# Ten fields looked up and sixteen gathered, with the projection's operands exchanged

### What is the reference?

```python
dense_out = jnp.maximum(dense_x @ w1 + b1, 0.0) @ w2 + b2
emb = jax.vmap(lambda t, idx: t[idx], in_axes=(0, 1), out_axes=1)(tables, sparse_x)
interaction = jnp.concatenate([emb.reshape(emb.shape[0], -1), dense_out], axis=1)
logits = jnp.maximum(interaction @ tw1 + tb1, 0.0) @ tw2 + tb2      # tw1: 1728 x 16
return jax.nn.sigmoid(logits)
```

### Which lines change?

One more field is looked up (ten tables, 130 steps in place of 117) and one fewer gathered (sixteen fields, 256 indirect DMAs, 32 chunks). In a whole step's projection the operands change places: `w_bd` (64 columns) is the weight, the turned table (128 columns) is streamed, and the two blocks b go to partitions 0 to 63 and 64 to 127 of the result. `take` then transposes in blocks of 32 x 32 where it copied. The last group of a table is projected as before. A key is one 16-bit integer made with one exclusive or, where it was the product of two f16 digits. The first keys go through PSUM with four matmuls and not eight. 54 matmuls on a tile of ones stand ahead of TensorE's work. All eight chunks of the last group of rows are added after the last step, three of them turned earlier.

```diff
-    LOOKED_UP = 9
+    LOOKED_UP = 10
-    TURNED = 3
+    TURNED = 5
@@ project
-                rows = SUB if g == WHOLE else P
                 if g == WHOLE:
                     turned = tableT[:, j % TURNED_TABLES, 0:GROUP_BLOCKS * D].rearrange("p (b d n) -> p d b n", d=DBLKS, b=GROUP_BLOCKS)
+                    for b in range(GROUP_BLOCKS):
+                        for d in range(DBLKS):
+                            last = pe.matmul(projected_ps[j % 2][0:SUB, b * UNITS:(b + 1) * UNITS], turned[:, d, b, :],
+                                             w_bd[:, (GATHERED + s) * DBLKS + d, :], start=d == 0, stop=d == DBLKS - 1)
                 else:
                     turned = tableT[:, j % TURNED_TABLES, :].rearrange("p (d b n) -> p d b n", d=DBLKS, b=GROUP_BLOCKS)
-                for b in range(GROUP_BLOCKS):
                     for d in range(DBLKS):
-                        last = pe.matmul(projected_ps[j % 2][0:rows, b * UNITS:(b + 1) * UNITS], turned[:, d, b, :],
-                                         w_bd[:, (GATHERED + s) * DBLKS + d, :], start=d == 0, stop=d == DBLKS - 1)
+                        for b in range(GROUP_BLOCKS):
+                            last = pe.matmul(projected_ps[j % 2][b * UNITS:(b + 1) * UNITS, 0:P],
+                                             w_bd[:, (GATHERED + s) * DBLKS + d, :], turned[:, d, b, :],
+                                             start=d == 0, stop=d == DBLKS - 1)
@@ take
-                    dve.tensor_copy(own[:, j % 2, :], projected_ps[j % 2][:, 0:P]).then_inc(taken_out, 1)
+                    dve.transpose(own[:, j % 2, :].rearrange("p (r h) -> p r h", r=RUN),
+                                  projected_ps[j % 2][:, 0:P].rearrange("p (r j) -> p r j", r=RUN)).then_inc(taken_out, 1)
@@ make_key
-                dve.scalar_tensor_tensor(key[:, s % 2, q * BANK:(q + 1) * BANK], row_bc[:, q, LO, :],
-                                         part_row[:, 0:1], row_bc[:, q, G1, :],
-                                         ALU.is_equal, ALU.mult).then_inc(key_ready, 1)
+                dve.tensor_scalar(key[:, s % 2, q * BANK:(q + 1) * BANK], row_bc[:, q, :], part_key[:, 0:1], None,
+                                  ALU.bitwise_xor).then_inc(key_ready, 1)
@@ TensorE, ahead of the steps and behind them
+            def run_up():
+                pe.wait_ge(ones16_ready, 1)
+                for _ in range(RUN_UP):
+                    pe.matmul(looked_ps[BANKS - 1][:, 0:P], ones16[:, :], ones16[:, :], start=True, stop=True)
...
+            run_up()
+            for n in range(BANKS):
+                spread_keys(n)
             project(0)
-            for n in range(BANKS):
-                spread_digits(n)
             project(1)
...
-            if waiting is not None:
-                add_chunk(waiting)
+            add_chunk(HELD[0])
+            add_chunk(HELD[1])
             for n in range(BANKS):
                 add_picked(n)
-                if 0 < n <= len(late_chunks):
-                    add_chunk(late_chunks[n - 1])
-            for n in late_chunks[BANKS - 1:]:
+                add_chunk(HELD[2 + n])
+            for n in HELD[2 + BANKS:]:
                 add_chunk(n)
```

More of the change, by code:

```diff
@@ L66, in embedding_mlp_kernel @@
     STEEP = 1024.0
-    LO, G1, HH, E1, DIGITS = 0, 1, 2, 3, 4
+    SPACE = 16
+    KEY, NONE, HH, E1, DIGITS = 0, 1, 2, 3, 4
     assert GROUP_ROWS == 1024 and BLOCK == 512 and P < REST <= H * SUB
@@ L74, in embedding_mlp_kernel @@
     DENSE_STEP = 5
-    FIRST_STEP, STEP, ADD, ISSUED, GATHER, LANDS = 14.5, 2.67, 0.95, 4.3, 1.28, 4.0
+    HELD = range((TGS - 1) * len(PAIRS), len(CHUNKS))
+    TURNED_BEFORE = 3
+    FIRST_STEP, STEP, ADD, ISSUED, GATHER, LANDS = 13.5, 2.4, 0.95, 4.3, 1.272, 4.3
     chunk_of_step, taken = [], 0
     for j in range(STEPS):
-        tg, pair = CHUNKS[min(taken, len(CHUNKS) - 1)]
+        tg, pair = CHUNKS[taken]
         last_gather = (tg * T4 + T4 - 1) * GATHERED + PAIRS[pair][-1] + 1
-        allowed = j > DENSE_STEP + 3 and j % GROUPS in (2, 5, 8, 11) or \
-            tg == LAST_TG and (j % GROUPS < WHOLE or j == STEPS - 1)
-        here = taken < len(CHUNKS) and allowed and FIRST_STEP + STEP * j + ADD * taken >= ISSUED + GATHER * last_gather + LANDS
+        allowed = j > DENSE_STEP + 3 and j % GROUPS in (2, 5, 8, 11) or tg == LAST_TG and j % GROUPS < WHOLE
+        here = taken < HELD[TURNED_BEFORE] and allowed and \
+            FIRST_STEP + STEP * j + ADD * min(taken, HELD[0]) >= ISSUED + GATHER * last_gather + LANDS
         chunk_of_step.append(taken if here else None)
         taken += here
-    late_chunks = range(taken, len(CHUNKS))
-    assert all(CHUNKS[n][0] == LAST_TG for n in late_chunks)
+    assert taken == HELD[TURNED_BEFORE]
     def columns(j):
@@ L113, in embedding_mlp_kernel @@
         sparse_sb = sb("sparse_sb", [P, TILES * F], i32)
+        first_sb = sb("first_sb", [P, F], i32)
         dense_sb = sb("dense_sb", [P, TILES, SUB])
@@ L144, in embedding_mlp_kernel @@
         column = sb("column", [P, SUB])
-        part_row = sb("part_row", [P, 1])
+        part_key = sb("part_key", [P, 1], i32)
         unit = sb("unit", [P, H_TOP])
@@ L153, in embedding_mlp_kernel, with of_digits @@
         row_index = sb("row_index", [P, TILES, GATHERED], i32)
-        local_wrap = sb("local_wrap", [P, TILES, LOOKED_UP])
-        local_wrapped = sb("local_wrapped", [P, TILES, LOOKED_UP])
+        picked = sb("picked", [P, B])
+        def of_digits(n):
+            return picked[:, n * LOOKED_UP * TILES:(n + 1) * LOOKED_UP * TILES].rearrange("p (s t) -> p s t", t=TILES)
+        local_wrap, local_wrapped = (of_digits(n).rearrange("p s t -> p t s") for n in range(2))
+        h_whole, h_apart, h_moved = (of_digits(n) for n in range(2, 5))
+        blk_q1, run_h, q0_h, above, groups_above = (of_digits(n).bitcast(i32) for n in range(5, 10))
         local = sb("local", [P, LOOKED_UP, TILES], i32)
-        stretched = sb("stretched", [P, LOOKED_UP, TILES], i32)
-        whole = sb("whole", [P, LOOKED_UP, TILES])
+        key_digit = sb("key_digit", [P, LOOKED_UP, TILES], i32)
         beyond = sb("beyond", [P, LOOKED_UP, TILES])
@@ L203, in embedding_mlp_kernel @@
         zero_ready = sem("zero_ready")
+        ones16_ready = sem("ones16_ready")
         ones_ready = sem("ones_ready")
@@ L210, in embedding_mlp_kernel @@
         spread_ready = sem("spread_ready")
-        lo_in_psum = sem("lo_in_psum")
-        group_in_psum = sem("group_in_psum")
-        group_taken = sem("group_taken")
+        keys_in_psum = sem("keys_in_psum")
+        keys_taken = sem("keys_taken")
+        digits_zeroed = sem("digits_zeroed")
         first_columns = sem("first_columns")
@@ L249, in embedding_mlp_kernel @@
         TABLE_LOADS = 3
-        STORE_STEP = 1
+        RUN_UP = 54
+        STORE_STEP = 2
+        ROWS_STEP = 4
         SUM_STEP = 1
         LAST_COLUMNS_STEP = 6
-        KEY_STEP = 7
+        KEY_STEP = 8
         DENSE_WEIGHTS = 4 + 4 + 4
@@ L262, in looked_weights, with load_digits @@
             queue.dma_start(w_bd[rows, cols, q * H_TOP:(q + 1) * H_TOP], tw1_v[:, cols, :]).then_inc(loaded, DMA)
+        def load_digits(queue, s, k, to, loaded):
+            of = digits_dram[s:s + 1, k, 0:].to_broadcast([P, BANKS * 2 * BANK])\
+                .rearrange("p (q k n) -> p q k n", q=BANKS, k=2)
+            queue.dma_start(to.rearrange("p q (k n) -> p q k n", k=1), of[:, :, 0:1, :]).then_inc(loaded, DMA)
         block = ctx.enter_context(nc.Block())
@@ L384, in _ @@
         def _(act):
+            act.dma_start(first_sb[:, :], sparse_x.rearrange("(p t) f -> p t f", t=TILES)[:, 0, :]).then_inc(first_loaded, DMA)
             act.wait_ge(zero_ready, 1)
@@ L389, in _, with take_key @@
             looked_weights(act, 3, (0, 1), weights_first)
[L391 to L394, removed]
+            for q in range(QS):
+                act.dma_start(b1_sb[q * H_BOT:(q + 1) * H_BOT, :], b1.rearrange("(h o) -> h o", o=1))\
+                   .then_inc(dense_weights, DMA)
+            act.dma_start(w2T[:, :], w2.rearrange("h d -> d h"), allow_slow_non_contiguous=True).then_inc(dense_weights, DMA)
+            act.dma_start(b2_sb[:, :], b2.rearrange("(h o) -> h o", o=1)).then_inc(dense_weights, DMA)
+            act.dma_start(tw1_dense[:, :], tw1[F * D:F * D + D, :]).then_inc(dense_weights, DMA)
+            act.dma_start(tb1_row[:, :], tb1.rearrange("(o h) -> o h", o=1)).then_inc(dense_weights, DMA)
+            def take_key(n):
+                act.wait_ge(keys_in_psum, n + 1)
+                act.activation(row_bc[:, ORDER[n], :], looked_ps[ORDER[n]][:, :], ACT.Copy).then_inc(keys_taken, 1)
             def columns_of(j, cols, made):
@@ L426, in high @@
                 act.activation(parts[:, j % SLOTS, 0, :], (diff if g else own)[:, j % 2, :], ACT.Copy).then_inc(high_ready, 1)
-            high(0)
-            for n in range(BANKS - 1):
-                take_group(n)
             act.wait_ge(bias_ready, 1)
```

(141 more changed lines are left out.)

60 lines of the change are left out of this document (16 added, 44 removed).

### Where does the old version spend its time?

One profiled execution on the slowest core, in us unless ns is written; L12 is line 12 of the kernel. 1 busy time (PEld: TensorE's weight loads), 2 busy tenths in 40 slices (PEclk: granted clock), 3 DMA queues, 4 the chain that ended last, 5 costly groups with the idle time before them and its releaser, 6 DMA issues.

```text
span 368.9 us, 6175 instructions
## 1 busy us (share of the span) xinstructions
PE 355.4 (96%) x2166; PEld 309.6 (84%) x2166; DVE 266.9 (72%) x648; ACT 247.1 (67%) x245; POOL 272.0 (74%) x286
## 2 busy tenths in 40 slices
PE   1899999999999999999999999999999999999996
PEld 1687788888888888888888888888888888888895
DVE  8767467677877687768876877688668867886481
ACT  1869667875977587757875777578757875787300
POOL 6777777777777777777777777777777777777750
PEclk9999999999999999999999999999999999999985
DMA  8899999828942894389527962797369633232320
GB/s 209 61 283 297 250 167 296 226 27 222 324 80 25 212 329 85 24 178 328 119 28 161 320 143 27 149 295 182 28 137 328 159 56 26 26 28 28 25 22 3
DMA packets 60330, 54.51 MB, mean 148 GB/s; under 512 B 20236, under 2 KB 54924, under 8 KB 59276
## 3 DMA queue, kind: packets, MB, share of 16 engines
q1 hardware_dynamic: 48828, 45.03, 42.1%
q0 software_dynamic: 8704, 8.93, 23.4%
q10 hardware_dynamic: 2768, 0.16, 0.5%
HBM read 53.94 MB, written 0.16 MB: 147 GB/s over the span
## 4 chain that ended last, share of the span: by engine, by line
PE 90%; SPq 4%; DMA 2%; ACT 1%; DVE 1%; issue 1%; ACTq 0%
PE looked_ps L775 53%; PE projected_ps L758 25%; PE hidden_ps L798 6%; PE last_ps L798 3%; DMA table_end<-in_L_rec_tables 2%; PE looked_ps L787 2%; SPq L262 1%; PE hidden_ps L833 1%; ACT onehot L399 1%; SPq L312 1%; SPq L310 0%; DVE tableT L577 0%; PE last_ps L833 0%; SPq L270 0%; SPq L313 0%
## 5 line engine op out<-in xcount | busy, mean ns | idle before, releaser
L378 POOL DMA_INDIRECT emb<-in_L_rec_tables,row_index x272 | 268.7, 988 | 83.8 <-issue 82.6
L399 ACT ACTIVATE onehot<-key,bias 128x2048 fp32r<-128x2048 f16 (+1 forms) x111 | 216.8, 1956 | 44.0 <-PE looked_ps L775 44.0
L775 PE MATMUL looked_ps<-onehot,parts 128*128 128x512 f32 x864 | 226.6, 404 | 0.0
L775 PEld LDWEIGHTS looked_ps<-onehot,parts 128*128 128x128 f32 x864 | 155.2, 190 | 28.9 <-DVE picked_sum L613 0.9
L758 PEld LDWEIGHTS projected_ps<-w_bd,tableT 128*128 128x128 f32 (+1 forms) x936 | 117.3, 188 | 17.8 <-issue 10.7
L758 PE MATMUL projected_ps<-w_bd,tableT 128*128 128x64 f32 (+1 forms) x936 | 117.3, 269 | 8.7 <-DVE tableT L577 8.2
L577 DVE STREAM_TRANSPOSE tableT<-table 128x512 f32<-128x512 f32 x108 | 76.0, 704 | 2.2 <-DMA table_end<-in_L_rec_tables 1.8
L582 DVE COPY own<-projected_ps 128x128 f32<-128x128 f32 x108 | 29.8, 276 | 44.9 <-PE projected_ps L758 44.7
L426 ACT ACTIVATE parts<-diff 128x128 fp32r<-128x128 f32 x99 | 29.4, 297 | 30.3 <-DVE diff L587 17.7
L602 DVE TENSOR_TENSOR parts<-diff,parts 128x128 fp32r<-128x128 f32 x99 | 28.7, 290 | 19.5 <-ACT parts L426 16.8
L587 DVE TENSOR_TENSOR diff<-own 128x128 f32<-128x128 f32 x99 | 28.9, 292 | 3.1
(11 more groups left out here) (99 smaller groups left out, 77.0 us busy)
## 6 DMA issues: line engine op xcount, KB each, us to landing
table<-in_L_rec_tables SPq DMA_DIRECT2D x8, 3072.0 KB
row_bc<-digits_dram SPq DMA_DIRECT2D x8, 1024.0 KB, 5.0
h_bc<-digits_dram SPq DMA_DIRECT2D x9, 512.0 KB, 8.8
emb<-in_L_rec_tables,row_index POOLq DMA_INDIRECT x272, 4.7
e_bc<-digits_dram SPq DMA_DIRECT2D x18, 128.0 KB, 6.5
table<-in_L_rec_tables SPq DMA_DIRECT2D x1, 1536.0 KB
table<-in_L_rec_tables SPq DMA_DIRECT2D x1, 1024.0 KB, 7.5
table<-in_L_rec_tables SPq DMA_DIRECT2D x1, 512.0 KB, 4.2
```

The costliest lines, as they stand in the source:

```text
L378: pool.indirect_dma_start(out=emb[:, tg % BUFFERS, f, t4 * D:(t4 + 1) * D], out_offset=None, in_=rows_v, in_offset=bass.IndirectOffsetOnAx ...
L399: act.activation(onehot[:, j % SLOTS, cols], key[:, s % 2, cols], ACT.Sigmoid, bias=bias[:, g:g + 1], scale=STEEP).then_inc(made, 1)
L775: last = pe.matmul(looked_ps[q][:, :], parts[:, j % SLOTS, part, :], onehot[:, j % SLOTS, q * BANK:(q + 1) * BANK], start=g == 0 and part ...
```

### How long did it take before?

| | before |
|---|---|
| median of 3 runs | 372.06 us |
| profiled execution | 370.71 us, span 368.9 us, mean granted clock 0.984 |
| PE busy | 355.4 us (96%) |
| PEld (weight loads) busy | 309.6 us (84%) |
| DVE busy | 266.9 us (72%) |
| ACT busy | 247.1 us (67%) |
| POOL busy | 272.0 us (74%) |
| chain that ended last | PE 90%, DMA queue of SyncE 4%, DMA 2% |

### Faster or slower?

New time over old: 1.0593, so slower.

The changed kernel takes 393.89 us (median of 4 runs, 393.15 to 395.73), the kernel before 372.12 us beside it (4 runs, 369.88 to 372.81). The ratio is 1.0593, with a 95% interval of 1.0552 to 1.0634: 21.8 us slower.

A forecast was written before the change was run, and what follows sets the result against it. TensorE was taken as the bound; lookups (+22.6, +0.7), a short projection (+0.7), chunks (-3.4) and exchanged projections (-25) gave -4 us, a shorter start 1 to 3 us more: 365.5 us forecast, range 352 to 377 us.

The forecast's parts named there:

- TensorE bounds the steps: In the late steady steps TensorE is busy for all of 32.00 us, so work added or shed there counts in full.
- The price of the tenth table: On TensorE: twelve lookups add 22.6 us and one last lookup 0.66 us; four chunks fewer save 3.4 us.
- The four chunks that go: TensorE's chunk matmuls for the field no longer gathered: four at 0.84 us each, 3.4 us saved.
- The new projection at 0.55 us: Each whole step's exchanged projection takes 0.55 us, division costs included: 66 us for 120 against 91 us for 108, 25 us won.
- The sum: TensorE's added and removed work over the whole kernel: 22.6 + 0.7 + 0.7 - 3.4 - 25 = -4 us.
- the tenth short projection: The added table's last group keeps a short projection on TensorE, costing 0.7 us.
- the two column halves overlap: In the exchanged projection both halves of TensorE's array run together: eight passes in 0.45 us, not about 0.9 us.
- the rival that was priced, no overlap: Exchanged projection stays at 0.9 us, each step pays 0.16 us besides: about 405 us at worst; no separate chance given.
- half the overlap: Middle case for the exchanged projection's column halves: some 385 us in all; no separate chance given.
- ScalarE as the next limit: In each step ScalarE needs 1.956 us plus 0.3 us for the parts, barely under a step of 2.43 us.
- A shorter start, 1 to 3 us: At the kernel's start, a shorter start should win 1 to 3 us beyond the sum.

### Why was the prediction wrong?

The main cause of the slower kernel: a tenth table adds 33 us of TensorE's work, and the exchanged projection wins only 0.08 us a step, because the division of the array that makes the projection shorter costs time on the way in and on the way out. Taken one after another: the tenth field alone took the kernel before from 371.55 to 408.43 us; with all other parts of the change but the exchange it took 404.74 us; with the exchange 393.89 us. (Beside these runs the kernel before took 371.55, 372.55 and 372.12 us.) The changed kernel with nine fields took 366.15 us.

- **TensorE bounds the steps: right.** It was busy for all of 32.00 us of a steady stretch, before and after, at a granted clock of 1.00. When each projection was issued twice, 46.4 us came on top, 0.39 us for each of the 0.43 us that the second set took.
- **The price of the tenth table: right but for the chunks.** Twelve lookups and one last lookup come on top, as forecast. The four chunks that go were put at 0.84 us each, 3.4 us. They are the chunks of the seventeenth field alone, with half the matmuls, as this line of the chain of the kernel before shows; four of them are about 1.7 us.

```profile
336.22 0.39 PE hidden_ps L798 x4
```

- **The new projection at 0.55 us, with entering and leaving the divided array in it: wrong, and this is the step that failed.** Its two terms were already 0.45 + 0.16 = 0.61 us, with which the sum would have been about +3 us; and the way in was not in them, as the 0.16 us was read from the lookup behind a 32-column projection alone. Measured: the work itself takes 0.43 us (what a second set of the same matmuls adds), the way in 0.16 us (0.59 us less 0.43 us), and the lookup behind is 0.17 us longer (2.04 or 2.07 in place of 1.88 us). That makes 0.76 us, against 0.84 us in the old form. The price is not that of ScalarE, nor of VectorE's transposes: with 128 columns of weights, which do not divide the array, and the same transposes, the lookup took 1.85 us.
- **The sum, with 0.76 us:** 22.6 + 0.7 us for lookups, 0.7 us for the tenth short projection, -1.7 us for the chunks, and 120 x 0.76 - 108 x 0.84 = 0.5 us for the projections where -25 us was forecast. That is +22.8 us; measured were +21.8 us. That the two come so close is in part luck, as the start, the stops of TensorE and the tail are not in the sum.
- **That the two column halves overlap: right.** The four matmuls take 0.43 us on two halves and 0.89 us one after another. So the rival that was priced, no overlap, was the wrong one to fear. The overlap came in full and most of its gain was spent on the two changes of division in each step: putting the old projection back in this kernel made it only 10.9 us slower (404.74 us). The prices of that rival do not follow from its own terms either: a projection of 0.9 us and 0.16 us more in each step give about 429 us and not 405 us, and half the overlap 383 us without the 0.16 us and 402 us with it, where 385 us was said.
- **ScalarE as the next limit: not reached.** Its 1.956 us was a mean with four instructions of a quarter of the size in it; a whole one takes 2.00 us. With 0.3 us for the parts that is still under a step of 2.64 us, and ScalarE was busy for 22.59 of 32.00 us.
- **A shorter start, 1 to 3 us: wrong in sum.** The first lookup begins 4.4 us earlier. But between the first and the last lookup TensorE then stands idle for 5.9 us, and before the change for 0.5 us, so the gain is lost again. These windows show it, before and after (stretch, its length in us, then us busy and instructions of PE, PEld, DVE, ACT and POOL, PEclk, DMA share, GB/s):

```profile
14.54:352.50 337.96, 337.48 (x2069) 293.45 (x2068) 246.66 (x598) 241.59 (x235) 258.41 (x262) 1.00 0.68 154
10.12:372.30 362.18, 356.32 (x2235) 255.16 (x2235) 263.79 (x670) 268.24 (x264) 244.88 (x253) 0.99 0.63 145
```

One of these stops came from ScalarE, which waited 5.6 us for the store of the digits (the keys made from the indices) before it could issue a load of them; with that load two steps later the kernel took 391.06 us.

- **The tail was not in the sum.** It went from 16.4 to 21.5 us: eight chunks stand behind the last step, as the change says, in place of five and a half. They run for the most part at the lower clock of 1.2 GHz, as these lines of the chain of the kernel after show (start us, us, tile, line, instructions):

```profile
372.30 1.93 PE last_ps L833 x16
...
384.82 5.21 PE last_ps L833 x24
```

A matmul instruction of a chunk takes 0.12 us in the first line and 0.22 us in the second. In the profiled executions the start (-4.4 us), the steps from the first lookup to the last (+24.2 us) and the tail (+5.1 us) make up the 24.9 us between the spans.

The Trainium skill, in "TensorEngine Tiling (Array Packing)", section "Tiling Modes", Key Properties, says that a change of the tiling mode drains TensorE, and that different tiles work in parallel. The trace agrees with both in its times: 0.16 us in, 0.17 us out, and 0.89 us down to 0.43 us between them. That what is paid on the way is a drain, no run shows; that section gives no time for one.

One thing stays open: in the kernel before with ten fields a lookup took 1.90 us and not 1.88 us, 2.4 us in 120 steps.

### What carries over to other kernels?

Count what a divided array costs on both sides: look at the duration of the matmuls that follow, not only of those that were made shorter. A short group of matmuls that alternates with full-array work gains little from column halves (0.43 us of work, 0.33 us around it); several such groups in a row share the price: two projections in a row took 1.02 us, where one took 0.59 us. And when work is moved from an engine with slack to the one that bounds the kernel, put the whole price of the moved work against the gain per step: 33 us had to be paid for with 108 gains of 0.08 us. And count what is taken away by its own instructions: the four chunks that went were half chunks.

### What did the runs show of the hardware?

- Two column halves of TensorE overlap fully for 64-column weights with 128 columns streamed: eight instructions in 0.43 us against 0.89 us with undivided weights, at a granted clock of 1.00.
- Going into a divided array costs 0.16 us (one set of matmuls takes 0.59 us, a second set adds 0.43 us) and out of it 0.17 us; the way out costs the same behind four matmuls and behind eight (a lookup of 2.04 us behind both). The 32-column projection pays on the way out too (lookup 2.04 us behind it, 1.85 us behind an undivided one).
- TensorE is shown as busy in the tail, and still its clock falls to half: it is busy for all of 20.00 us from 360 to 380 us at a mean granted clock of 0.89, and the clock is at 0.50 from 380 us to the end. Before it fell, from 372.30 us on, TensorE ran matmuls of 16 and 64 columns.
- VectorE's exclusive or on 16-bit integers, with a constant per partition, takes 378 ns for 512 columns, where the product of two f16 digits took 736 ns; ScalarE's activation takes the same from 16-bit integers as from f16, 2,000 and 2,002 ns for 2,048 columns. Neither engine bounds the kernel, so neither showed in the time.
